# A reordered audio tower: new queues, banks and loads, own hidden buffers per step, one-pass norms, stores in two pieces

## Chip, cores and metric

The kernel runs on all 8 cores of one Trainium2 chip (trn2), two dies of four cores. Each core takes 4 of the 32 batch rows and talks to no other. The metric is the device time of one execution, in microseconds, of the slowest core; lower is better.

## The reference

For each batch row of 250 frames with 128 features:

```python
xq, kq = sign(x), sign(kernel)                       # +1 / -1
h = (conv1d_valid(xq, kq, taps=3) + bias - mean) * rsqrt(var + 1e-3) + beta   # [248, 64]
z = layernorm(h)
a = layernorm(z) * g1 + b1                           # ln1
q, k, v = split(a @ qkv_w + qkv_b)
p = softmax(q @ k.T + rel_bias) * scale              # one head, 248 x 248
h = h + layernorm((p @ v) @ proj_w + proj_b) * g2 + b2
x = layernorm(h)
score = x @ Wg.T + bg                                # 8 experts, the best 2 by softmax
h = h + sum_e combine[e] * (relu(x @ W1[e].T + b1[e]) @ W2[e].T + b2[e])      # 64 -> 256 -> 64
```

All experts are computed for all rows; combine is zero for those not chosen.

## The kernel before

Each core holds 4 rows of 248 positions, a row as two tiles of 124 positions (NJ = 2, T = 124). Five engines have each a queue written out by hand as a list of named steps, and a step waits on semaphores for what it reads. Engines work in order: a step that waits holds up all that stand behind it on its engine. The 8 PSUM banks are handed from product to product in the order of the lists in BANKS; `free(name)` on TensorE waits until the product before it in the bank was drained.

- Loads. SyncE issues chan, four loads of x (one per row), rowp (row parameters for 128 partitions), two halves of w1 by partition (512 KB each), w2. ScalarE issues part and the two pieces of hankel (the relative bias, 112 and 12 partitions).
- Opening. VectorE makes signs (sign), TensorE convolves (conv, shift), VectorE scales out of PSUM (conv_out) and takes statistics (stats, moments, variance); GpSimd makes the power -0.5 (power) and h + b2 (residual, needs rowp). ScalarE subtracts the mean (centre_in, L555, two passes per row) and VectorE multiplies (normalise_in, L775).
- Attention, for each row: z_T, keys, values, scores (two tiles i of a row), the custom VectorE operation that adds the bias and takes the minimum (scores_out), exps on ScalarE, prob_T, attend. ScalarE copies most of the products out of PSUM (`..._out`). Between them ScalarE and GpSimd split w1 into a high and a low part (w1_high, w1_low), 8 chunks.
- The attention output is normalised (gain, add_attention), and the experts' input is normalised on VectorE: centre_ffn (L769), x_high (L823, rounded to the matmul's type), x_low (L831, the rest, two passes), then x_T.
- Experts, in three steps of 1, 2 and 1 rows. Per step 16 first-layer products w1(n) of two matmuls each (L438, L439), n from 0 to 47; each is drained by a relu on ScalarE or VectorE into hid; 8 second-layer halves (w2, w2_last, L452) make the products y0 to y10 and last0 to last3. VectorE weighs them (weigh, weigh_last) with the combine weights, GpSimd adds (add_products, add_last), TensorE transposes the sum into out (out_all, out_first, out_last), VectorE adds h (finish, L922), SyncE stores (store, L284).
- Combine weights of a step go comb_T (TensorE), comb_T_out (ScalarE), then SyncE writes them to DRAM (c_dram, L273), waits for it, and loads them back spread over 64 partitions in four loads (cbc, L279); the first two serve pairs 0 and 1, the last two pairs 2 and 3.
- `warm=` puts idle bf16 matmuls of 256 columns (L307) before a step on TensorE, after its bank's wait and before its other waits: 28 at the start, 4 to 6 at the steps of the opening, 2 at nearly every step of attention. hid has 16 buffers shared by the three steps, so a relu also waits until the step before has read its buffer (`wait_step_before`).

## Time and profile before

| | |
|---|---|
| median of 3 runs | 77.45 us (76.98 to 77.49) |
| the profiled execution | 77.43 us |
| its span on cores 0 to 7 | 75.2, 73.8, 73.1, 74.0, 74.4, 75.1, 75.1, 74.9 us |
| TensorE matmul, weight load | busy 68.5 us (91%), 51.9 us (69%) |
| VectorE, ScalarE, GpSimd | busy 46.0 us (61%), 35.4 us (47%), 24.4 us (32%) |
| DMA | 5.08 MB, mean 68 GB/s |

The span runs from the first to the last instruction or transfer of a core. Records of one engine overlap by some 0.1 us where it works without a gap, so the distance from start to start is shorter than a record.

### The profile page before, as it was taken

What the parts mean: (1) busy time and instruction counts of PE and PEld (TensorE: products, weight loads), DVE (VectorE), ACT (ScalarE), POOL (GpSimd) and SP (SyncE); (2) the same over time, 40 slices, a digit from 0 to 9 for tenths busy, and PEclk for the clock granted to TensorE, in tenths of its full rate; (3) what the DMA queues carried; (4) which work ended last, traced back from release to release, by engine and by line L of the source; (5) the groups of instructions that cost most, each with busy time, mean ns of one, the idle gap of its engine ahead of it and who ended that gap; (6) DMA issues with size and microseconds to landing.
All of it is one profiled execution on the core that took longest, in us unless ns stands there. A gap on an engine that the chain in (4) does not pass through costs nothing.

```text
span 75.2 us, 1683 instructions; the slowest of 8 cores (73.1 to 75.2 us)
## 1 busy us (share of the span) xinstructions
PE 68.5 (91%) x507; PEld 51.9 (69%) x507; DVE 46.0 (61%) x230; ACT 35.4 (47%) x100; POOL 24.4 (32%) x41
## 2 busy tenths in 40 slices
PE   5995999992999999999999999999999999999900
PEld 4783778871888889889777797544873369965900
DVE  4207731960232677999998499967546378965510
ACT  0701014344688689448937499921593006930000
POOL 2120008592600377763433030030510478003300
PEclk9999999999999999999999999999999999999999
DMA  1895498951000000000000004413890154100021
GB/s 10 215 194 122 91 230 209 211 102 44 0 4 0 0 4 9 0 0 0 0 0 0 0 17 108 130 41 98 227 207 13 51 151 88 22 0 0 1 60 40
DMA packets 4253, 5.08 MB, mean 68 GB/s; under 512 B 1497, under 2 KB 3990, under 8 KB 4118
## 3 DMA queue, kind: packets, MB, share of 16 engines
q1 hardware_dynamic: 3950, 4.59, 26.9%
q10 hardware_dynamic: 296, 0.40, 2.0%
q8 instruction: 4, 0.07, 0.5%
q14 instruction: 3, 0.02, 0.1%
HBM read 4.70 MB, written 0.29 MB: 66 GB/s over the span
## 4 chain that ended last, share of the span: by engine, by line
PE 70%; DMA 18%; SPq 4%; ACT 1%; issue 1%; DVE 0%
PE bank L452 19%; DMA w_raw<-in_w1T 18%; PE bank L438 11%; PE bank L439 10%; PE bank L307 9%; PE bank L379 4%; PE bank L397 4%; PE bank L386 2%; SPq L268 2%; PE bank L481 2%; PE bank L364 2%; PE bank L371 2%; PE bank L407 1%; PE bank L417 1%; SPq L291 1%
## 5 line engine op out<-in xcount | busy, mean ns | idle before, releaser
L307 PE MATMUL bank<-const-bfloat16-1.0 128*128 128x256 bf16 x128 | 22.1, 289 | 2.1 <-ACT kk L529 1.4
L595 ACT ACTIVATE hid<-bank,part 128x248 f32<-128x248 f32 (+1 forms) x32 | 15.9, 538 | 8.2 <-PE bank L439 7.8
L307 PEld LDWEIGHTS bank<-const-bfloat16-1.0 128*128 128x128 bf16 x128 | 12.2, 106 | 6.6 <-ACT kk L529 1.6
L452 PE MATMUL bank<-hid,w_sb 128*64 128x248 f32 (+1 forms) x104 | 15.2, 428 | 0.0
L438 PE MATMUL bank<-xT,w_hi 128*128 128x256 f32 (+1 forms) x48 | 14.6, 330 | 0.0
L439 PE MATMUL bank<-xT,w_lo 128*128 128x256 f32 (+1 forms) x48 | 14.0, 316 | 0.0
L620 POOL TENSOR_TENSOR rstd<-vin,half 124x2 f32<-124x2 f32 x12 | 8.3, 704 | 10.8 <-DVE vin L763 8.4
L452 PEld LDWEIGHTS bank<-hid,w_sb 128*64 128x64 f32 x104 | 6.6, 136 | 6.4 <-issue 3.0
L438 PEld LDWEIGHTS bank<-xT,w_hi 128*128 128x128 f32 x48 | 9.0, 188 | 1.2 <-issue 0.4
L898 DVE TENSOR_SCALAR hid<-bank,part 128x248 f32<-128x248 f32 (+1 forms) x16 | 8.7, 553 | 1.1 <-PE bank L439 1.0
L439 PEld LDWEIGHTS bank<-xT,w_lo 128*128 128x128 f32 x48 | 9.0, 188 | 0.4
L635 POOL TENSOR_TENSOR w_lo<-w_raw,w_hi 128x256 fp32r<-128x256 f32 x8 | 5.8, 732 | 6.5 <-ACT w_hi L547 6.5
L907 DVE SCALAR_TENSOR_TENSOR prod<-bank,part,cbc 128x248 f32<-128x248 f32 (+1 forms) x9 | 4.9, 558 | 4.4 <-PE bank L452 3.5
L649 POOL TENSOR_TENSOR acc<-prod 128x248 f32<-128x248 f32 (+1 forms) x3 | 2.7, 886 | 13.6 <-DVE prod L907 13.6
L785 DVE CUSTOM_DVE_ANT_0 s_sb<-bank,hankel 124x248 f32<-124x248 f32 x8 | 3.3, 410 | 5.5 <-PE bank L379 5.5
L379 PE MATMUL bank<-kk,zT 65*124 65x248 f32 x16 | 4.7, 371 | 0.0
L630 POOL TENSOR_TENSOR hb<-h,rowp 124x128 f32<-124x128 f32 x4 | 1.9, 466 | 7.7 <-DMA rowp<-in_by_row 7.3
L571 ACT ACTIVATE prob<-s_sb,smin 124x248 f32<-124x248 f32 x8 | 4.0, 499 | 0.8 <-DVE smin L785 0.7
L649 POOL TENSOR_TENSOR acc<-acc,prod 128x248 f32<-128x248 f32 (+1 forms) x3 | 2.7, 895 | 4.1 <-DVE prod L907 4.1
L547 ACT ACTIVATE w_hi<-w_raw 128x256 fp32r<-128x256 f32 x8 | 3.1, 408 | 1.9 <-DMA w_raw<-in_w1T 1.9
L397 PE MATMUL bank<-v,pT 124*124 124x64 f32 x32 | 3.9, 265 | 0.0
L529 ACT ACTIVATE pT<-bank 124x248 f32<-124x248 f32 x8 | 3.0, 379 | 1.7 <-PE bank L386 1.7
(103 smaller groups left out, 97.5 us busy)
## 6 DMA issues: line engine op xcount, KB each, us to landing
w_raw<-in_w1T SPq DMA_DIRECT2D x2, 512.0 KB, 12.2
cbc<-c_dram SPq DMA_DIRECT2D x8, 124.0 KB, 3.6
cbc<-c_dram SPq DMA_DIRECT2D x4, 248.0 KB, 5.0
w_sb<-in_w2T SPq DMA_DIRECT2D x1, 512.0 KB, 14.1
x_in<-in_x SPq DMA_DIRECT2D x4, 125.0 KB, 5.4
out<-o SPq DMA_DIRECT2D x4, 62.0 KB
part<-in_by_part ACTq DMA_DIRECT2D x1, 206.0 KB, 2.7
hankel<-in_table_rev ACTq DMA_DIRECT2D x1, 162.8 KB, 5.0
```

Source lines behind the costliest of these rows:

```text
L307: nc.tensor.matmul(ps[:, 0:256], idle[:, 0:128], idle, start=True, stop=True)
L379: fills(nc.tensor.matmul(ps[0:T, 0:SEQ], zT[:, b, j * T:(j + 1) * T], kk[b][:], start=True, stop=True), f"s{i}")
L397: last = nc.tensor.matmul(ps[0:T, j * C:(j + 1) * C], pT[b][:, k, j * T:(j + 1) * T], v[b][:, k, :], start=(k == 0), stop=(k == NJ - 1))
L438: nc.tensor.matmul(ps[:, 0:NW[s]], w1_hi[:, col:col + 128], xT[s][:], start=True, stop=False)
L439: fills(nc.tensor.matmul(ps[:, 0:NW[s]], w1_lo[:, col:col + 128], xT[s][:], start=False, stop=True), f"w1_{n}")
L452: last = nc.tensor.matmul(ps[C * e2:C * e2 + C, 0:cols.stop - cols.start], w2_sb[:, 2 * pair + e2, k, :], hid[2 * slot + e2][:, cols], sta ...
L595: drains(nc.scalar.activation(hid[2 * slot + e2][:, 0:N[s]], product(f"w1_{n}")[:, 0:N[s]], ACT.Relu, bias=b1_sb[:, 2 * expert + k:2 * exp ...
L620: nc.gpsimd.tensor_tensor(rstd[i][b][:], vin[i][b][:], half[:, 0:NJ], ALU.pow).then_inc(s_pow[i], 1)
L635: nc.gpsimd.tensor_tensor(w1_lo[:, cols], w1_raw[:, cols], w1_hi[:, cols].bitcast(F32), ALU.subtract).then_inc(s_w1l, 1)
L649: nc.gpsimd.tensor_tensor(acc[i][:], one[:], other[:], ALU.add).then_inc(s_acc, 1)
L898: drains(nc.vector.tensor_scalar(hid[2 * slot + e2][:, 0:N[s]], product(f"w1_{n}")[:, 0:N[s]], b1_sb[:, 2 * expert + k:2 * expert + k + 1] ...
L907: drains(nc.vector.scalar_tensor_tensor(prod[i][:], product(f"y{i}")[:, 0:N[s]], b2_sb[:, pair:pair + 1], cbc[s][:, pair, :], ALU.add, ALU ...
```

## The change

- New orders for the steps of all five engines and for the products in BANKS.
- Loads: x row 0 alone, rows 1 to 3 in one load with one semaphore (s_x); rowp moves from SyncE's queue to the end of ScalarE's; w1 in two halves by column with a semaphore each (four loads).
- hid has one buffer per first-layer product (48); wait_step_before is gone. A second-layer product is now issued whole (four matmuls).
- centre_in and centre_ffn are gone. One VectorE operation per tile subtracts the mean and multiplies (normalise); x_high is a copy and x_low a subtraction.
- Each store goes out in two pieces, 112 and 12 partitions; the order is 0, 1, 3, 2.
- 26 idle matmuls at the start and 8 more (before attn_weights, conv(1), keys(0)); none elsewhere.

```diff
-            for b in range(NB):
-                load_x(b)
-            sp.dma_start(rowp[:], by_row_in.partition_broadcast(128)).then_inc(s_row, 16)
-            for lo in (0, C):
-                sp.dma_start(w1_raw[lo:lo + C, :], w1T).then_inc(s_w1, 16)
+            sp.dma_start(x_in[:, 0, :], x[:, 0, :]).then_inc(s_x0, 16)
+            sp.dma_start(x_in[:, 1:NB, :], x[:, 1:NB, :]).then_inc(s_x, 16)
+            for i in range(W1_LOADS):
+                cols = slice(i * E * HID // W1_LOADS, (i + 1) * E * HID // W1_LOADS)
+                for lo in (0, C):
+                    sp.dma_start(w1_raw[lo:lo + C, cols], w1T[:, cols]).then_inc(s_w1[i], 16)
...
-                sp.dma_start(out_rows[b], o_sb[b][:]).then_inc(s_out, 16)
+                sp.dma_start(out_rows[b][0:HANKEL_ROWS], o_sb[b][0:HANKEL_ROWS]).then_inc(s_out, 16)
+                sp.dma_start(out_rows[b][HANKEL_ROWS:T], o_sb[b][HANKEL_ROWS:T]).then_inc(s_out, 16)
...
-        hid = [sb(f"hid{i}", [128, max(N)]) for i in range(2 * SLOTS)]
+        hid = [sb(f"hid{i}", [128, N[i // (2 * SLOTS)]]) for i in range(STEPS * 2 * SLOTS)]
...
+    "zT3 pT7 w1_5 w1_8 w1_15 w1_10 w1_20 w1_17 w1_22 y4 w1_28 y9 last3 out2".split(),
...
+            def normalise(i, b, dst):
+                dve.wait_ge(s_ag[i], b + 1)
+                dve.wait_ge(s_pow[i], b + 1)
+                for j in range(NJ):
+                    mean, inv_dev = moment(i, b, j)
+                    last = nc.vector.tensor_scalar(dst[:, j, :], ln_source(i, b)[:, j, :], mean, inv_dev,
+                                                   ALU.subtract, ALU.mult)
+                return last
...
             def x_high(b):
+                dve.wait_ge(s_xn, b + 1)
+                nc.vector.tensor_copy(xhl[b][:, :, 0:C], xn[b][:]).then_inc(s_hi, 1)
             def x_low(b):
+                nc.vector.tensor_tensor(xhl[b][:, :, C:2 * C], xn[b][:], xhl[b][:, :, 0:C].bitcast(F32), ALU.subtract
+                                        ).then_inc(s_lo, 1)
```

The new orders, TensorE first, then ScalarE, GpSimd and the start and end of VectorE:

```diff
+            qkv_weights(); attn_weights(warm=3); inv_rows(); conv(0); shift(0); conv(1, warm=4); shift(1); conv(3)
+            conv(2); shift(3); z_T(0); shift(2); keys(0, warm=1); values(0); z_T(1); scores(0); scores(1); values(1)
+            keys(1); z_T(2); prob_T(0); z_T(3); prob_T(1); scores(2); scores(3); keys(3); attend(0); keys(2)
+            prob_T(3); scores(6); values(2); scores(4); scores(5); prob_T(2); values(3); scores(7); attend(1)
+            prob_T(5); prob_T(4); prob_T(6); prob_T(7); attend(2); x_T(0); attend(3); gate(0); w1(5); w1(11); w1(9)
+            w1(7); w1(1); w1(8); w1(14); w1(2); w1(0); w1(6); w1(4); w1(13); x_T(1); w1(15); w1(12); w1(3); w2(1)
+            w1(10); x_T(2); w2(0); gate(1); w1(20); w1(18); w1(24); w1(16); w1(17); w1(26); w1(19); comb_T(0)
+            w1(27); w1(22); w1(21); x_T(3); w1(29); w2(4); comb_T(1); gate(2); w1(35); w1(47); w1(40); w1(41)
+            w1(45); w1(32); w1(39); w1(33); w1(44); w1(43); w1(34); w1(23); w1(38); w1(30); w2(8); w2(5); comb_T(2)
+            w1(31); w1(36); w1(37); w1(25); w1(46); w1(28); w2(2); w2(6); w2_last(2); w2(9); w1(42); w2_last(0)
+            w2(10); w2_last(1); out_all(0); w2_last(3); out_first(3); out_all(1); out_last(3); out_all(2)
...
+            qkv_weights_out(); inv_rows_out(); attn_weights_out(); z_T_out(0); keys_out(0); values_out(0)
+            z_T_out(1); exps(0); exps(1); keys_out(1); prob_T_out(0); z_T_out(3); z_T_out(2); prob_T_out(1)
+            values_out(1); w1_high(0); exps(2); exps(3); keys_out(3); w1_high(1); keys_out(2); prob_T_out(3)
+            w1_high(2); w1_high(3); w1_high(4); w1_high(5); values_out(2); prob_T_out(2); exps(4); exps(5); exps(6)
+            exps(7); prob_T_out(4); prob_T_out(5); prob_T_out(7); prob_T_out(6); values_out(3); w1_high(6)
+            w1_high(7); x_T_out(0); relu(5); relu(9); relu(7); relu(1); relu(14); relu(8); relu(2); relu(4)
+            x_T_out(1); relu(15); gate_exp(0); relu(3); relu(0); relu(13); x_T_out(2); relu(20); relu(24); relu(16)
+            relu(17); gate_exp(1); relu(19); relu(27); comb_T_out(0); relu(21); x_T_out(3); comb_T_out(1); relu(35)
...
+            bn_powers(); power(LN_IN, 0); residual(0); residual(1); power(LN_IN, 1); residual(2); residual(3)
+            power(LN_IN, 2); power(LN_IN, 3); w1_low(0); w1_low(1); power(LN_ATTN, 0); w1_low(2); w1_low(3)
...
+            bn_variance(); bn_bias_less_mean(); kernel_signs(); ln_matrix(); gate_weights(); bn_diagonals(); sign(0)
+            conv_out(0); sign(1); stats(LN_IN, 0); sign(2); moments(LN_IN, 0); sign(3); variance(LN_IN, 0)
+            conv_out(1); stats(LN_IN, 1); normalise_in(0); moments(LN_IN, 1); value_bias(); variance(LN_IN, 1)
...
+            gate_indices(2); relu(39); gate_one_hot(2); gate_difference(2); relu(43); gate_exp_sum(2); weigh(1)
+            weigh(0); relu(30); gate_p1(2); gate_p2(2); gate_parts(2); combine(2); weigh(4); weigh(5); relu(46)
+            relu(28); weigh(2); weigh(6); weigh_last(2); weigh(8); weigh(9); weigh_last(0); weigh(10); weigh_last(1)
+            finish(0); weigh_last(3); finish(1); finish(3); finish(2)
```

## Rows read from the trace of the kernel before

**Rows 1.** Span and mean granted clock of two of the cores.

```profile
core 0: 75.2 us, clock 1.000
...
core 5: 75.1 us, clock 0.990
```

**Rows 2.** The page: busy time, granted clock in 40 slices, chain by line, costliest group.

```profile
PE 68.5 (91%) x507; PEld 51.9 (69%) x507; DVE 46.0 (61%) x230; ACT 35.4 (47%) x100; POOL 24.4 (32%) x41
...
PEclk9999999999999999999999999999999999999999
...
PE bank L452 19%; DMA w_raw<-in_w1T 18%; PE bank L438 11%; PE bank L439 10%; PE bank L307 9%; PE bank L379 4%; PE bank L397 4%; PE bank L386 2%; SPq L268 2%; PE bank L481 2%; PE bank L364 2%; PE bank L371 2%; PE bank L407 1%; PE bank L417 1%; SPq L291 1%
...
L307 PE MATMUL bank<-const-bfloat16-1.0 128*128 128x256 bf16 x128 | 22.1, 289 | 2.1 <-ACT kk L529 1.4
```

**Rows 3.** Timeline of core 5, opening, VectorE and GpSimd: start, length, [idle before].

```profile
11.65 0.29 DVE L722 TENSOR_SCALAR xs<-x_in 128x250 bf16<-128x250 f32 x1 [0.15 <-DMA x_in<-in_x]
...
12.88 0.45 POOL L630 TENSOR_TENSOR hb<-h,rowp 124x128 f32<-124x128 f32 x1 [8.67 <-DMA rowp<-in_by_row]
...
14.11 0.47 DVE L775 TENSOR_TENSOR z<-centred,rstd 124x128 f32<-124x128 f32 x1
```

**Rows 4.** Chain of waits of core 5 in order of time: start, length, what.

```profile
4.82 13.15 DMA w_raw<-in_w1T
...
19.13 0.42 PE bank L379 x2
...
35.23 0.13 PE bank L438
```

**Rows 5.** Groups by line and form, core 0: count, busy us, mean ns, idle before.

```profile
L547 ACT ACTIVATE w_hi<-w_raw 128x256 fp32r<-128x256 f32 x8 | 3.1, 408 | 1.9 <-DMA w_raw<-in_w1T 1.9
...
L831 DVE SCALAR_TENSOR_TENSOR xhl<-centred,rstd,xhl 124x64 fp32r<-124x64 f32 x8 | 2.4, 341 | 0.0
...
L555 ACT ACTIVATE centred<-h,mv 124x64 f32<-124x64 f32 x8 | 2.3, 338 | 1.6 <-DVE mv L750 1.6
...
L704 DVE TENSOR_SCALAR lnW<-part,chan 65x65 f32<-65x65 f32 x1 | 0.2, 242 | 0.0
```

**Rows 6.** Timeline of core 0, ScalarE, late in attention.

```profile
33.58 0.38 ACT L529 ACTIVATE xT<-bank 128x248 fp32r<-128x248 f32 x1 [1.08 <-PE bank L407]
33.87 0.50 ACT L571 ACTIVATE prob<-s_sb,smin 124x248 f32<-124x248 f32 x1
...
34.46 0.50 ACT L571 ACTIVATE prob<-s_sb,smin 124x248 f32<-124x248 f32 x1
```

**Rows 7.** Chain of waits of core 0: attend(3), and the end.

```profile
37.77 0.82 PE bank L397 x8
...
71.53 0.29 DVE o L922
```

**Rows 8.** Timeline of core 0: SyncE's queue of combine writes and loads, and VectorE's wait.

```profile
42.40 0.34 SPq L273 DMA_DIRECT2D c_dram<-cT  x1
43.77 3.64 SPq L279 DMA_DIRECT2D cbc<-c_dram  x4
...
50.19 2.52 SPq L279 DMA_DIRECT2D cbc<-c_dram  x4
...
57.95 2.52 SPq L279 DMA_DIRECT2D cbc<-c_dram  x4
...
55.60 0.73 DVE L907 SCALAR_TENSOR_TENSOR prod<-bank,part,cbc 128x496 f32<-128x496 f32 x1 [0.95 <-DMA cbc<-c_dram]
```

**Rows 9.** Stretches: loads on core 0, the stores on core 6. Last: clock, DMA share, GB/s.

```profile
2.00:3.00 1.00, 1.00 (x7) 0.72 (x5) 0.00 (x0) 0.67 (x1) 0.00 (x0) 1.00 0.98 255
...
73.00:74.00 1.00, 0.00 (x0) 0.00 (x0) 0.00 (x0) 0.00 (x0) 0.00 (x0) 0.50 0.32 72
```

**Rows 10.** Stretches of core 0, L307 alone: TensorE matmuls and weight loads.

```profile
1.00:2.00 1.00, 1.00 (x6) 0.68 (x5) 1.00 0.30 32
...
4.00:5.00 1.00, 1.00 (x11) 0.89 (x9) 1.00 0.79 178
```

More of the change, by code:

```diff
@@ L197, in audio_tower @@
         s_pow = [sem(f"ln{i}_rstd_ready") for i in range(3)]
-        s_ctr = [sem(f"ln{i}_centred") for i in range(3)]
+        s_xn = sem("xn_ready")
         s_hb = sem("hb_ready")
@@ L500, in _ @@
             pe.wait_ge(s_chan, 16)
-            inv_rows(warm=4); conv(0, warm=4); shift(0); qkv_weights(warm=4); conv(1, warm=4); shift(1)
-            attn_weights(warm=4); conv(2, warm=4); shift(2); conv(3, warm=4); shift(3); z_T(0, warm=6)
-            keys(0, warm=6); values(0, warm=2); z_T(1, warm=2); scores(0, warm=2); scores(1, warm=2); z_T(2, warm=2)
-            keys(1, warm=2); values(1, warm=2); prob_T(0, warm=2); z_T(3, warm=2); prob_T(1, warm=2)
-            scores(2, warm=2); scores(3, warm=2); attend(0, warm=2); keys(2, warm=2); prob_T(2, warm=2)
@@ L931, in _ @@
-            normalise_in(2); scores_out(0); normalise_in(3); scores_out(1); scaled_eps(0); scores_out(2)
-            scores_out(3); stats(LN_ATTN, 0); moments(LN_ATTN, 0); scaled_eps(1); variance(LN_ATTN, 0); gain(0)
-            add_attention(0); scores_out(4); stats(LN_FFN, 0); scores_out(5); moments(LN_FFN, 0)
-            stats(LN_ATTN, 1); variance(LN_FFN, 0); centre_ffn(0); moments(LN_ATTN, 1); variance(LN_ATTN, 1)
-            gain(1); x_high(0); scaled_eps(2); x_low(0); add_attention(1); scores_out(6); stats(LN_FFN, 1)
@@ L936, in _ @@
-            scores_out(7); moments(LN_FFN, 1); stats(LN_ATTN, 2); variance(LN_FFN, 1); centre_ffn(1)
-            moments(LN_ATTN, 2); gate_first(0); scaled_eps(3); variance(LN_ATTN, 2); gain(2); x_high(1)
-            gate_sum(0); relu(2); x_low(1); add_attention(2); gate_largest(0); stats(LN_FFN, 2)
-            gate_difference(0); gate_indices(0); moments(LN_FFN, 2); gate_one_hot(0); variance(LN_FFN, 2)
-            centre_ffn(2); gate_exp_sum(0); stats(LN_ATTN, 3); gate_p1(0); moments(LN_ATTN, 3); gate_p2(0)
@@ L941, in _ @@
-            x_high(2); gate_parts(0); x_low(2); combine(0); variance(LN_ATTN, 3); gain(3); add_attention(3)
-            stats(LN_FFN, 3); gate_first(1); moments(LN_FFN, 3); gate_sum(1); centre_ffn(3); gate_largest(1)
-            variance(LN_FFN, 3); relu(13); gate_difference(1); gate_indices(1); relu(15); gate_exp_sum(1)
-            gate_one_hot(1); gate_p1(1); x_high(3); gate_p2(1); relu(18); gate_parts(1); x_low(3); combine(1)
-            relu(21); weigh(0); weigh(1); gate_first(2); gate_sum(2); gate_largest(2); weigh_last(0)
@@ new lines, in _ @@
+            conv_out(0); sign(1); stats(LN_IN, 0); sign(2); moments(LN_IN, 0); sign(3); variance(LN_IN, 0)
+            conv_out(1); stats(LN_IN, 1); normalise_in(0); moments(LN_IN, 1); value_bias(); variance(LN_IN, 1)
+            conv_out(3); conv_out(2); normalise_in(1); stats(LN_IN, 2); stats(LN_IN, 3); moments(LN_IN, 2)
+            moments(LN_IN, 3); variance(LN_IN, 2); variance(LN_IN, 3); scores_out(0); scores_out(1); normalise_in(2)
+            normalise_in(3); scaled_eps(0); scores_out(2); scores_out(3); stats(LN_ATTN, 0); scaled_eps(1)
@@ new lines, in _ @@
+            moments(LN_ATTN, 0); variance(LN_ATTN, 0); gain(0); scores_out(6); scores_out(4); add_attention(0)
+            scores_out(5); stats(LN_FFN, 0); moments(LN_FFN, 0); scores_out(7); variance(LN_FFN, 0); scaled_eps(2)
+            stats(LN_ATTN, 1); moments(LN_ATTN, 1); variance(LN_ATTN, 1); normalise_ffn(0); gain(1); scaled_eps(3)
+            x_high(0); x_low(0); add_attention(1); stats(LN_ATTN, 2); stats(LN_FFN, 1); moments(LN_ATTN, 2)
+            moments(LN_FFN, 1); variance(LN_ATTN, 2); gain(2); gate_first(0); variance(LN_FFN, 1); gate_sum(0)
@@ new lines, in _ @@
+            stats(LN_ATTN, 3); relu(11); moments(LN_ATTN, 3); add_attention(2); normalise_ffn(1); stats(LN_FFN, 2)
+            x_high(1); moments(LN_FFN, 2); x_low(1); variance(LN_FFN, 2); relu(6); gain(3); gate_largest(0)
+            normalise_ffn(2); gate_difference(0); x_high(2); gate_indices(0); x_low(2); gate_one_hot(0); relu(12)
+            relu(10); variance(LN_ATTN, 3); gate_exp_sum(0); gate_p1(0); gate_p2(0); gate_parts(0); combine(0)
+            add_attention(3); gate_first(1); stats(LN_FFN, 3); gate_sum(1); moments(LN_FFN, 3); relu(18)
```

158 lines of the change are left out of this document (47 added, 111 removed).

## The prediction

> **What bounds the kernel now.** I read the eight cores first. The time is that of the slowest, and cores 0 and 5 end within 0.1 us of each other [rows 1]. The span is 75.2 us of an execution of 77.43 us, so 2.2 us lie around it; the median of the three runs is 77.45, so the sum can be made on the profiled execution. The page's busy lines say that TensorE is the candidate (68.5 of 75.2 us), VectorE comes second at 61% [rows 2]. But the costliest single group is L307, the idle matmuls: 128 of them, 22.1 us of records [rows 2]. So "TensorE is busy" does not mean that its own work bounds. The chain of waits separates the stages; I follow core 5, which has both of the opening's delays:
>
> - Opening, up to the first score matmul at 19.13 us [rows 4]. The third late row of x reaches VectorE at 11.65, the power for row 0 sits on GpSimd behind a residual add that waited 8.67 us for the row parameters, and so z of row 0 starts at 14.11 [rows 3]. Then ScalarE, in order, stands at the first w1_high until the w1 load lands at 17.97, and the keys of row 0 leave behind it; the first score matmul is at 19.13 [rows 4].
> - Attention, 19.13 to the first w1 matmul at 35.23 [rows 4]: 16.1 us. TensorE shows no gap, but its chain is threaded with pairs of idle matmuls; L307 is 9% of core 0's chain, 6.6 us, nearly all of it here [rows 2].
> - Experts, 35.23 to the last matmul's end at 71.5: 36.3 us, TensorE almost without a gap [rows 4, 7].
> - Tail, 71.5 to 75.2: VectorE's last add at 71.53, and the stores [rows 7].
>
> **Opening, part by part.** x rows 1 to 3 become one load issued second; rowp goes to ScalarE's queue, behind the hankel loads, which holds up nothing that ScalarE needs before about 6 us. The bytes ahead of x's end are the same plus rowp's 116.5 KB, and the issue is some 0.9 us earlier, so I let the last x land at 11.0 instead of 11.6 on a late core. New on VectorE: sign(1) stands ahead of stats(LN_IN, 0) and waits for all of x, so everything queued behind it waits too, and row 0's norm with it. From 11.0, with VectorE's steps from start to start as on the timeline of before: three signs at 0.2, stats 0.28, moments 0.16, variance 0.1 to 12.2; the power now goes first on GpSimd (0.7) to 12.9; conv_out(1) and stats(1) fit in between; normalise_in(0) 12.95 to 13.3. z_T, its eviction, keys with one idle matmul, values and z_T(1) (0.2, 0.4, 0.6, 0.4, 0.2 with their hand-overs) bring the first score matmul to 15.3. w1 is now first touched by ScalarE after values_out(1), some 4 us later in its order, long after its first half lands; rowp's wait stands behind the power. Against 19.13 that is -3.8 us. On a core with early x it is more, but the slowest core counts.
>
> **Norms in one pass.** Two ScalarE passes of 338 ns per row go; VectorE's one 0.2 us pass for z becomes two per-partition passes of at most 0.24 each (nearest row: 242 ns for 65x65 with a column operand). For the experts' input, 0.2 + 0.2 + two of 0.2 (L831; its mean of 341 holds one of 786, beside a w1_low on GpSimd, so 0.28 each and 0.2 from start to start) become 0.34 + 0.14 + 0.2 [rows 5]. VectorE changes by 0.1 us a row either way: nothing, under TensorE and ScalarE. ScalarE has 2.3 us less to do, nearly all of it before the first exponential.
>
> **Attention.** All pairs of idle matmuls go; TensorE's own work is then 10 us, so something else is next. I sum ScalarE from the first exponential: 8 x 0.59, 3 keys, 2 zT and 3 values at 0.2 to 0.28, 8 probability evictions at 0.28, 8 w1_high at 0.33 (records of 0.41 that overlap), in all 11.4 us [rows 5, 6]; the first starts 1.05 us after the first score matmul, x_T_out(0) adds 0.3. Before, the same list had gaps before most of its members, as 1.08 us at x_T_out(0) [rows 6]. Following the hand-overs of the new order I find one stretch, about 0.8 us around exps(2), where ScalarE waits for VectorE. So x_T_out(0) ends 13.5 us after the first score, gate(0) passes, and w1(5) starts at 13.9 against 16.1: -2.2 us. attend(3) and two prob_T, which stood after w1(0), lie before it now, which the next sum credits. VectorE needs 7.7 us for all up to x_low(0): covered. The deferred w1_low pieces on GpSimd put power(LN_ATTN, 0) behind w1_low(1), which waits for the second w1_high; who waits is add_attention(0), then scores_out(5); that costs ScalarE nothing as long as it has w1_high(2) to (5) to do, 1.3 us, and 1 us if not.
>
> **Experts.** Of the 36.3 us, 0.6 are idle matmuls, 0.2 a prob_T and 0.82 attend(3) [rows 7]: 34.7 us stay, 1.8 of them small hand-overs (counted from the pieces of that chain, 32 w1 at 0.24 and 16 at 0.455, second layer 0.88 narrow and 1.74 wide, the rest 4.2, they are 32.9). The own hid buffers take away only waits that were already met. Relus are 15 on VectorE and 33 on ScalarE against 16 and 32: nothing. What is new is the combine chain on SyncE. comb_T_out(0) stands behind relu(19) and relu(27) and leaves near 11.9 after w1(5), where it stood 7 us after w1(0). The queue then needs the write (1.4 us), 3.6 us for four issues, and the next write queues behind that data; I get the first issue of cbc(1) at 19.0. In the trace the first pair of these loads was landed 5.4 us after that issue (50.19, wait over at 55.60), and cbc(2) was issued 7.8 us after cbc(1) (57.95) [rows 8]. So weigh(4) can start at 24.4. Bank 4 holds y4 and then w1_28, and TensorE arrives at w1(28) at 22.95: it waits 2.2 us, and relu(28), w2(6) and all behind it with it. cbc(2) then lands at 31.0 and 32.9; weigh(10), two or three GpSimd adds at 0.7 and out_all(2) follow: TensorE ends 36.5 after w1(5). Against 36.3: +0.2, the gain of the removed 1.6 us spent on this chain.
>
> **Stores.** While the four stores flow alone, the DMA engines are 0.32 busy at 72 GB/s; loads over 128 partitions reach 0.98 and 255 GB/s [rows 9]. The last store is landed 3.7 us after the last matmul, behind two others. In pieces of 112 and 12 partitions the data should take 0.3 us each instead of 0.9. Last matmul to add 0.3, two issues 0.55, landing 1.4 (the bare write of the first combine, 42.40 to 43.77 [rows 8]): 2.4 us, with queueing. -1.3 us. From below: two more issues with no faster data would cost +0.5. The Trainium skill (DMA: Bandwidth & Descriptors, "Why a DMA increments its semaphore by 16 and not by 1") says that a queue uses the largest number of engines up to 16 that divides the partition count, which gives 4 for 124 and 16 for 112; the 0.32 above is near 4 of 16, so the trace agrees. Without the rule the tail would stay 3.7 and the sum 71.8.
>
> **Sum.** 77.4 - 3.8 - 2.2 + 0.2 - 1.3 = 70.3; hand-overs that I passed over in the opening (some ten at 0.02 to 0.05 us) make it 70.5.
>
> **Rivals.**
> - The combine chain is off the path (cbc(1) lands by the time of w1(28)): -2.2, 68.3 us. For it: my issue times of the four loads are from one core, where two of them were slow (3.64 us against 2.5 for the later four). Against it: the rows of step 2 before show the same data queue.
> - The clock falls in the opening or in parts of attention. For it: on core 6 the granted clock stood at 0.50 by 73.0, some 1.5 us after the last matmul [rows 9]; the change leaves TensorE with nothing from about 8.6 us to the last x on a late core, 2.4 us, and at three quarters busy after that. Against it: on core 0 the granted clock stayed full in every slice, that of the w1 stall too [rows 2]. At the kernel's start idle matmuls pass at 6 per us, and three microseconds later at 11 [rows 10], a factor near two. Half rate (1.2 GHz) from 11 us over the serial path conv, z_T, keys, scores costs 1.5 us, and as much again once in attention, less what ScalarE hides: +2, 72.5 us. The Trainium skill (TensorE: Matmul & The Clock Gate, "Why this matters for your kernels") warns against gaps of TensorE in mid-kernel for this reason; by it this case is the one to expect on late cores.
> - Slower: the clock stays at 1.2 GHz through all of attention, because TensorE never gets dense enough. Its 10 us of work become 20 and it bounds there: 20 instead of 13.9, with the opening's 1.5 that is +7.6: 78.1 us. It decides from 7 us at the lower level's price on; the half-busy tail of core 6 is its only row.
> - Attention does not shorten, because the norm chain over VectorE and GpSimd to x_low(1), x_low(2) or the scores_out behind add_attention paces it as before: 16.1 instead of 13.9, 72.7 us.
>
> **How the numbers follow.** Forecast case 0.42, clock in parts 0.30, combine chain off the path 0.13, attention not shortened 0.08, slower 0.07. Predicted 70.5. The low end is the case without the combine chain, 68.0; the high end takes in clock and attention cases with their spread, 74.0. Within 1% of 77.45, about what a measurement of this kernel can tell from no change, there is only a mixture of clock case and missed gains: 0.05. Faster 0.88, slower 0.07.
>
> **What would show it.** In the changed kernel: first score matmul near 15 us on the late cores, and sign(1) waiting for x (opening); no wait of ScalarE over 0.5 us between the second exponential and x_T_out(0), w1(5) near 29 us (attention); weigh(4) waiting for cbc about 4 us and TensorE about 2 us at the matmul of w1(28) (combine chain); the last store landed 2.4 us after the last matmul at well over 100 GB/s (stores). Granted clock under 1.00 between 8 and 30 us, or zT, kk and score matmuls at twice their length, would make the prediction wrong, as would a wait for data of x beyond 12 us.

## The result: 87.1 us, slower by 12%

The changed kernel takes 87.05 us (median of 6 runs, 86.55 to 89.11) against 77.47 us on the same chip; the ratio is 1.124, with a 95% interval of 1.118 to 1.129. The profiled execution took 86.55 us. Executions slowed by a lower clock on one die or on a few cores are left out of the comparisons; where only one other is left, its time stands without an interval.

First the cores of the changed kernel, to be read beside [rows 1]:

```profile
core 0: 82.3 us, clock 0.785
core 1: 84.3 us, clock 0.783
...
core 7: 80.6 us, clock 0.806
```

All eight are long, and all eight have lost a fifth of TensorE's clock. The page of core 1, beside [rows 2]:

```profile
PE 74.2 (88%) x413; PEld 56.3 (67%) x413; DVE 45.4 (54%) x233; ACT 33.3 (39%) x93; POOL 24.3 (29%) x41
...
PEclk9999955555555555555559999999999999999995
```

TensorE has 94 idle matmuls fewer and is busy 5.7 us longer. The clock row says when: from the sixth slice to the twenty-first it is half. Stretches of core 1 (columns: length, busy time with instructions of PE, PEld, DVE, ACT, POOL, then granted clock, DMA share, GB/s):

```profile
7.00:9.00 2.00, 1.54 (x14) 1.04 (x13) 0.29 (x1) 0.33 (x2) 0.00 (x0) 1.00 0.94 211
9.00:11.00 2.00, 0.57 (x7) 0.47 (x5) 0.88 (x7) 0.00 (x0) 0.00 (x0) 0.81 1.02 215
11.00:13.00 2.00, 2.00 (x16) 1.71 (x15) 1.04 (x7) 0.31 (x1) 1.57 (x3) 0.50 1.02 188
...
21.00:41.00 20.00, 20.00 (x82) 17.71 (x81) 8.75 (x55) 10.94 (x37) 8.42 (x12) 0.50 0.01 1
...
43.00:45.00 2.00, 2.00 (x14) 2.00 (x14) 1.16 (x10) 1.61 (x5) 0.69 (x1) 0.65 0.04 8
45.00:49.00 4.00, 4.00 (x34) 2.78 (x32) 3.72 (x23) 3.02 (x9) 0.58 (x1) 1.00 0.00 0
```

TensorE was busy 0.57 of the 2 us from 9 to 11, fell to 1.2 GHz (0.50), and stayed there for 30 us in which its records leave no gap at all; it came back only 3.8 us into the w1 products (2.4 to 3.8 us over the eight cores). That the records leave no gap says little about speed, as the ends of matmul records are modelled. What TensorE waited for around the fall, from the timeline of core 1:

```profile
10.12 0.29 DVE L691 TENSOR_SCALAR xs<-x_in 128x250 bf16<-128x250 f32 x1 [1.67 <-DMA x_in<-in_x]
...
10.56 0.81 PE L333 MATMUL bank<-kq,xs 128*124 128x64 bf16 x6 [1.43 <-DVE xs L691]
...
11.50 0.31 ACT L522 ACTIVATE vW<-bank,rowp 65x64 f32<-65x64 f32 x1 [3.97 <-DMA rowp<-in_by_row]
```

and of core 4, where x was in time; the first line is a stretch, as above:

```profile
12.00:13.00 1.00, 0.00 (x0) 0.00 (x0) 0.16 (x3) 0.00 (x0) 0.00 (x0) 0.63 0.97 247
...
13.40 0.31 ACT L522 ACTIVATE vW<-bank,rowp 65x64 f32<-65x64 f32 x1 [4.92 <-DMA rowp<-in_by_row]
...
13.77 0.62 PE L346 MATMUL bank<-part,z 124*64 124x124 f32 x2 [1.78 <-ACT vW L522]
```

On core 1 the clock fell in the wait for the joint load of x, which had 4 idle matmuls to cover it. On core 4 TensorE stood for rowp on its new queue, as the eviction of vW waits for it and z_T(0) waits for vW; but that wait began at 12.0 us and the clock fell at 12.3, so most of the wait came after the fall. On cores 0, 2 and 6 the clock had fallen at 9.2 to 9.4 us, before TensorE stood for the last x at all. Core 0:

```profile
7.23 0.51 PE L296 MATMUL bank<-const-bfloat16-1.0 128*128 128x256 bf16 x3 [0.48 <-ACT qkvT L510]
...
9.65 1.03 PE L296 MATMUL bank<-const-bfloat16-1.0 128*128 128x256 bf16 x4 [0.46 <-DVE h L697]
```

```profile
9.00:10.00 1.00, 0.54 (x4) 0.28 (x3) 0.29 (x1) 0.00 (x0) 0.00 (x0) 0.64 1.12 236
```

On seven of the eight cores TensorE had not stood for more than 0.5 us at once, from the fifth microsecond on, when the clock fell (at 9.2 to 12.3 us). So no single long wait explains the fall there; it came in an opening with many short ones.

The first w1 matmul of core 1 starts at 40.63; the chain of waits, which counts a matmul from the end of the one before, has it at 40.78. It puts the trips of the combine weights and the last add at:

```profile
40.78 0.41 PE bank L427
...
54.15 1.38 DMA c_dram<-cT
55.55 0.63 SPq L269
...
58.13 4.43 DMA c_dram<-cT
62.58 0.57 SPq L269
63.20 4.93 DMA cbc<-c_dram
68.15 0.75 DVE prod L873
68.94 0.49 PE bank L427
...
80.58 0.29 DVE o L888
```

The first score matmul is at 17.57. The tail on SyncE's queue, beside [rows 7]:

```profile
80.04 0.43 SPq L274 DMA_DIRECT2D out<-o  x1
80.50 0.48 SPq L275 DMA_DIRECT2D out<-o  x1
81.03 0.39 SPq L274 DMA_DIRECT2D out<-o  x1
81.47 0.48 SPq L275 DMA_DIRECT2D out<-o  x1
81.99 0.39 SPq L274 DMA_DIRECT2D out<-o  x1
82.43 0.48 SPq L275 DMA_DIRECT2D out<-o  x1
```

So on core 1, forecast in brackets: opening 17.6 (15.3), attention 23.1 (13.9), experts 39.9 (36.5), tail 3.8 (2.4), around the span 2.2 (2.2); 86.6 in all against 70.3.

The data of the stores did get faster. Stretches of 0.2 us while a store flows, first of core 0 before, then of core 1 of the changed kernel (last: clock, DMA share, GB/s):

```profile
73.40:73.60 0.20, 0.00 (x0) 0.00 (x0) 0.00 (x0) 0.00 (x0) 0.00 (x0) 1.00 0.32 70
...
82.00:82.20 0.20, 0.00 (x0) 0.00 (x0) 0.00 (x0) 0.00 (x0) 0.00 (x0) 0.50 0.81 177
```

They flow in bursts now, with little in between, because each store waits for its two issues.

### The profile page after: what moved, and what is told of

The parts are those of the page before. It is cut to its first block, busy times and chain, and to the rows that moved or that the text cites. A ratio compares the mean times of both kernels' runs of the same rounds, so it can differ in the third digit from the quotient of the medians.

```text
span 84.3 us, 1484 instructions; the slowest of 8 cores (80.6 to 84.3 us)
## 1 busy us (share of the span) xinstructions
PE 74.2 (88%) x413; PEld 56.3 (67%) x413; DVE 45.4 (54%) x233; ACT 33.3 (39%) x93; POOL 24.3 (29%) x41
## 4 chain that ended last, share of the span: by engine, by line
PE 62%; DMA 23%; SPq 4%; ACT 4%; DVE 2%; issue 1%
PE bank L440 12%; DMA x_in<-in_x 10%; PE bank L368 8%; PE bank L386 8%; DMA c_dram<-cT 7%; DMA cbc<-c_dram 6%; PE bank L427 6%; PE bank L428 4%; PE bank L375 4%; PE bank L353 4%; SPq L269 4%; ACT hid L565 4%; PE bank L360 3%; PE bank L333 3%; PE bank L339 3%; PE bank L346 2%
## 5 line engine op out<-in xcount | busy, mean ns | idle before, releaser
L427 PE MATMUL bank<-xT,w_hi 128*128 128x256 f32 (+1 forms) x48 | 16.5, 361 | 2.4 <-DVE prod L873 2.4
L428 PE MATMUL bank<-xT,w_lo 128*128 128x256 f32 (+1 forms) x48 | 15.5, 339 | 0.0
L427 PEld LDWEIGHTS bank<-xT,w_hi 128*128 128x128 f32 x48 | 10.3, 215 | 4.2 <-DVE prod L873 2.6
L368 PE MATMUL bank<-kk,zT 65*124 65x248 f32 x16 | 7.8, 632 | 0.0
L386 PEld LDWEIGHTS bank<-v,pT 124*124 124x124 f32 x32 | 7.3, 326 | 0.8 <-ACT pT L510 0.4
L296 PE MATMUL bank<-const-bfloat16-1.0 128*128 128x256 bf16 x34 | 5.8, 330 | 1.7 <-PEq L955 0.8
L386 PE MATMUL bank<-v,pT 124*124 124x64 f32 x32 | 7.3, 408 | 0.0
L296 PEld LDWEIGHTS bank<-const-bfloat16-1.0 128*128 128x128 bf16 x34 | 3.7, 116 | 3.2 <-issue 0.7
L368 PEld LDWEIGHTS bank<-kk,zT 65*124 65x124 f32 x16 | 4.6, 328 | 0.5
L360 PEld LDWEIGHTS bank<-vW,zT 65*124 65x124 f32 x16 | 4.2, 328 | 0.6 <-DVE h L697 0.2
```

The source lines that it names most:

```text
L296: nc.tensor.matmul(ps[:, 0:256], idle[:, 0:128], idle, start=True, stop=True)
L360: last = nc.tensor.matmul(ps[0:T, j * C:(j + 1) * C], zT[:, b, j * T:(j + 1) * T], vW[:], start=True, stop=True)
L368: fills(nc.tensor.matmul(ps[0:T, 0:SEQ], zT[:, b, j * T:(j + 1) * T], kk[b][:], start=True, stop=True), f"s{i}")
L386: last = nc.tensor.matmul(ps[0:T, j * C:(j + 1) * C], pT[b][:, k, j * T:(j + 1) * T], v[b][:, k, :], start=(k == 0), stop=(k == NJ - 1))
L427: nc.tensor.matmul(ps[:, 0:NW[s]], w1_hi[:, col:col + 128], xT[s][:], start=True, stop=False)
L428: fills(nc.tensor.matmul(ps[:, 0:NW[s]], w1_lo[:, col:col + 128], xT[s][:], start=False, stop=True), f"w1_{n}")
```

## The experiments

"Attention" below is the time from the first score matmul to the first w1 matmul, "experts" from there to the end of the last matmul. The kernel before has 16.0 on every core and 36.5 to 37.1. The changed kernel has 23.1 on every core and 37.2 to 40.9. The runs were spread over several chips; each ratio is against the kernel before on the same chip.

**1. Idle matmuls back in attention and opening of the changed kernel.**

```diff
-inv_rows(); conv(0); ... conv(3) ... z_T(0); keys(0, warm=1); ... scores(0); scores(1); ...
+inv_rows(warm=4); conv(0, warm=4); ... conv(3, warm=4) ... z_T(0, warm=6); keys(0, warm=6); ... scores(0, warm=2); ...
```

> The changed kernel with idle matmuls put back: 2 before every product of attention from the first scores on, 4 to 6 at the products of the opening, as before; all else as changed. Clock theory (TensorE fell to 1.2 GHz for want of the idle matmuls, and all else of the change is sound): granted clock 1.00 from 5 us to the end of TensorE's work on every core, attention from first scores to first w1 some 16 us instead of 23, 74 to 76 us in all. Order theory (the new orders are slow in themselves): clock back at 1.00 but above 80 us.

81.3 us, from one execution (the others took 80.6 to 86.7; the trace is of the one of 80.6). The clock was full through opening and attention on all cores, so of the loss of 9.6 us some 5.8 are the clock, by this one execution. The clock theory's mechanism holds and its 74 to 76 us do not; a time above 80 with the clock back is what the order theory said. Attention took 17.7 us, not 16. What else is left shows in the waits of TensorE on core 0:

```profile
PE bank L427 <- DVE prod L873: 2.6, 1, 2.6
```

That is w1(28) behind y4's weigh(4), which waits for cbc(1). On cores 0 and 3 the clock fell once more in that wait.

**2. The kernel before without its attention pairs.**

```diff
-scores(0, warm=2); scores(1, warm=2); ... scores(7, warm=2)
+scores(0); scores(1); ... scores(7)
```

> The kernel before without its pairs of idle matmuls from the first scores on; the opening's stay. Clock theory: the granted clock falls to 0.50 within some microseconds of the first scores and returns only in the experts' matmuls; 84 to 88 us. Order theory, or if the fall needs the late x of the changed opening: the clock stays and the time falls with the 6 us of idle matmuls to about 73 us.

76.5 and 77.2 us, the time of neither theory. Attention shortened to 14.1 to 15.0 us, but the clock fell on all cores for some microseconds around 30 us and the experts took 37.1 to 38.2, so that little came out of it. With the opening's idle matmuls in place it did not fall at the start, and no execution looked like the changed kernel. So the order before, too, cannot hold its clock through attention without the pairs.

**3. The changed kernel with a warmed opening only.**

```diff
-inv_rows(); conv(0); shift(0); conv(1, warm=4); ... z_T(0); shift(2); keys(0, warm=1); values(0); z_T(1)
+inv_rows(warm=4); conv(0, warm=4); shift(0); conv(1, warm=16); ... z_T(0, warm=6); ... keys(0, warm=6); values(0, warm=2); z_T(1, warm=2)
```

> The changed kernel with idle matmuls in the opening alone (16 before conv(1), across the wait for x; 4 to 6 at the others), none from the first scores on. If attention's own matmuls cannot hold the clock: it is at 1.00 until about 15 to 20 us, then 0.50 until the experts' matmuls; 83 to 87 us. If the fall came from the wait for x and a warm TensorE holds itself: 1.00 throughout, 71 to 74 us.

81.3 us from one execution (the others to 83.1, of which this is the trace), between the two forecasts. Stretches of core 5, then of core 0:

```profile
22.00:26.00 4.00, 4.00 (x28) 3.20 (x27) 2.68 (x15) 4.00 (x17) 2.29 (x4) 1.00 0.00 0
...
32.00:34.00 2.00, 1.55 (x13) 1.34 (x13) 2.00 (x16) 0.62 (x2) 0.97 (x2) 1.00 0.03 8
```

```profile
22.00:26.00 4.00, 4.00 (x27) 3.25 (x26) 2.42 (x14) 4.00 (x17) 1.82 (x3) 1.00 0.00 0
...
30.00:32.00 2.00, 1.47 (x12) 1.18 (x10) 1.97 (x8) 1.60 (x6) 1.67 (x3) 1.00 0.00 0
32.00:34.00 2.00, 2.00 (x11) 1.91 (x11) 2.00 (x13) 0.38 (x1) 0.97 (x3) 0.51 0.03 8
```

The same order, in which TensorE came to the first scores at 2.4 GHz, keeps that clock through attention without one idle matmul on core 5 and loses it on core 0 at 32 us, behind 2 us with gaps (1.47 of 2 us busy). Core 4 lost it at 31.6 us. On the six cores with the full clock up to w1 attention took 14.6 to 14.8 us. But four of those six lost it at 33.8 to 34.4 us, around the first w1 products; only cores 2 and 5 kept it there. So the forecast's 13.9 was nearly right for the order; what it lacked was the clock.

**4. The kernel before with stores in two pieces.**

```diff
-sp.dma_start(out_rows[b], o_sb[b][:]).then_inc(s_out, 16)
+sp.dma_start(out_rows[b][0:112], o_sb[b][0:112]).then_inc(s_out, 16)
+sp.dma_start(out_rows[b][112:T], o_sb[b][112:T]).then_inc(s_out, 16)
```

> The kernel before with each store in pieces of 112 and 12 partitions. If 124 partitions use few DMA engines and 112 use all: the end comes 2.4 us after the last matmul instead of 3.7, 76.2 us against 77.4. If the pieces only add issues: 77.4 to 77.9 us.

76.92 us, ratio 0.990 (0.985 to 0.995): 0.8 us, faster as forecast in kind. The tail shrank from 3.7 us to 2.95 on half of the cores and 3.2 on the others, and the DMA share during a store rose to 0.85 at 186 GB/s (core 0, 71.2 to 71.4 us).

**5. Only the gap ahead of conv(1) bridged, in the changed kernel.**

```diff
-conv(1, warm=4)
+conv(1, warm=16)
```

> The changed kernel with 16 idle matmuls instead of 4 ahead of conv(1), where TensorE stands and waits for the last x; nothing else. Theory A (what throws the clock down is this one gap, and a TensorE that kept its clock over it keeps it through most of attention, as it did in the kernel with a warmed opening): most cores show a granted clock of 0.9 and more between 12 and 35 us, the time falls from 87.1 to 82 to 84. Rival B (the whole opening is too sparse, the products between conv(1) and the first scores need their idle matmuls too): the clock falls some microseconds later, at the serial products z_T and keys, and the time stays at 85 to 87.

87.5 us, with 88.8 to 89.4 in three other executions; the trace is of the one of 89.4. Core 0:

```profile
14.00:16.00 2.00, 1.84 (x19) 1.32 (x18) 1.55 (x10) 0.00 (x0) 0.45 (x1) 1.00 0.38 107
16.00:18.00 2.00, 1.95 (x10) 1.58 (x11) 1.59 (x8) 0.74 (x2) 1.57 (x3) 0.70 0.01 2
18.00:20.00 2.00, 2.00 (x8) 1.64 (x8) 0.84 (x10) 0.65 (x2) 1.27 (x2) 0.50 0.00 0
20.00:24.00 4.00, 4.00 (x17) 3.27 (x16) 1.68 (x9) 2.82 (x11) 0.08 (x1) 0.50 0.02 6
```

The clock was full at 14 to 16 us and fell at the serial products z_T and keys. It had already been at 1.2 GHz from 10.0 to 13.4 us, having fallen just as the added idle matmuls began, and so on three other cores; the remaining four kept it up to 13.9 to 14.4. Theory A is refuted: bridging the gap at x alone is not enough. Which of the opening's other idle matmuls are needed is not shown.

Two of those four cores show what the new opening does with the clock full nearly to its end. Core 3, whose clock was 1.00 up to 14 us, with the last sign and the first scores:

```profile
10.57 0.25 DVE L691 TENSOR_SCALAR xs<-x_in 128x250 bf16<-128x250 f32 x1
...
15.65 1.86 PE L368 MATMUL bank<-kk,zT 65*124 65x248 f32 x4
```

Core 4 came to the first scores at 15.35, with its last sign at 9.70.

**6. Experiment 1 with the trip through DRAM out of the chain.**

```diff
-sp.wait_ge(s_cw[s], 16)
-src = c_dram[s].rearrange("(r e) n -> e r n", e=2)[e2, pairs]
+src = w1T[0:E, 0:N[s]].rearrange("(r e) n -> e r n", e=2)[e2, pairs]   # issued behind the load of w2
```

The combine weights are written to DRAM and not read back; rows of w1 stand in their place, so this kernel leaves the right weighting out.

> The changed kernel with idle matmuls in opening and attention, and the combine weights' way through DRAM taken out of the chain: the write stays, but the spread loads read rows of w1 from DRAM behind the load of w2, so that weigh waits only for second-layer products. The output's expert part is then weighted with wrong numbers. Theory A (what is left against the kernel before, some 3.5 us, is the wait for the second step's combine weights at w1(28), and the fall of the clock that follows it): 76 to 78 us, no wait of TensorE over 0.5 us at w1(28), no core with a clock under 0.97 in the experts' stage. Rival B (the new order of attention and experts costs it): 79.5 to 81.5 us, w1(28) without a wait but TensorE's end as late after the first w1 as before the edit.

77.02 us, ratio 0.987 (0.980 to 0.993), every core with a clock of 0.988 and more, experts 35.0 to 35.6 us, no wait of TensorE on a product's weights. So the trip costs experiment 1 some 4.3 us (between chips; 4.4 to 4.9 us against experiment 7 on the same chip). The write of the second step, with no loads ahead of it, landed in 1.4 us, where it took 4.4 in the changed kernel:

```profile
c_dram<-cT SPq DMA_DIRECT2D x1, 15.5 KB, 1.4
```

Attention is 17.7 us here: the pairs at nearly every step cost 3 us over the 14.7 of experiment 3.

**7. Experiment 1 with w1_28 in the bank of w1_31.**

```diff
-"... w1_22 y4 w1_28 y9 last3 out2"    "... w1_0 y0 w1_31"       weigh(4); weigh(5); relu(46); relu(28)
+"... w1_22 y4 y9 last3 out2"          "... w1_0 y0 w1_31 w1_28"  relu(28); weigh(4); weigh(5); relu(46)
```

> The changed kernel with idle matmuls in opening and attention; w1_28 goes into the bank of w1_31 instead of behind y4, and relu(28) goes ahead of weigh(4) on VectorE. The trip through DRAM is as late as before. Theory A (half of the loss is that w1(28), y2 and y6 stand behind the wait for weigh(4) although they need no combine weights): TensorE does 2 to 3 us of work inside the wait, 78.5 to 80 us. Rival B (VectorE and the banks of y4 and y9 wait for the same weights, so the work that is pulled forward only makes the next wait longer): 80.5 to 82 us, with the wait now at y9 or last2.

Ratio 1.047 (1.036 to 1.057), 81.4 and 81.9 us: nothing gained, rival B. In the trace (80.9 us) TensorE no longer stands at w1(28), and the chain of core 5 goes over the third trip instead:

```profile
57.73 4.80 DMA c_dram<-cT
```

**8. The kernel before with the trip taken out.** The edit of experiment 6.

> Control: the kernel before with the same bypass (the combine weights are written, nothing waits for them; the spread loads read rows of w1 behind the load of w2, so the experts are weighted with wrong numbers). Theory A (in the order before, the trip through DRAM is hidden, but for 0.9 us of VectorE that TensorE does not feel): within 0.5 us of the kernel before, 77.0 to 77.9. Rival B (the trip bounds the end of the kernel before too): 75 to 76.5 us.

Ratio 1.019 (1.010 to 1.028), neither theory. Seven cores have spans of 73.0 to 75.5 us against 73.1 to 75.2: the trip is hidden in the old order, as theory A said, and the longer time is that of single cores. The profiled execution (88.0 us) has core 2 at 85.8 us with a clock of 0.858, at 1.2 GHz from 10.2 us on. TensorE had stood 2.0 us there, up to 7.78, behind the late first row of x, as on core 6 of experiment 17; the early loads of 2 MB are new, and no run isolates them.

**9. The loads alone.** The load part of the diff on the kernel before.

> The kernel before with the loads of the change alone: x row 0, rows 1 to 3 in one load, rowp at the end of ScalarE's queue, w1 in two halves by column; no step moved. Theory A (the opening was held up by the fourth issue of x, by rowp and by the whole w1 ahead of the first keys): first score matmul at 17 to 18 us instead of 19.0, time 76.0 to 76.8. Rival B (the bytes ahead of the last x and of w1 are what counts, and rowp now shares the engines with x): first scores within 0.4 us of 19.0, time within 0.4 us of the kernel before.

Ratio 1.000 (0.996 to 1.005): rival B. Core 6 of its profile (an execution of 82.0 us) is the changed kernel in small; its signs and its clock:

```profile
12.48 0.28 DVE L724 TENSOR_SCALAR xs<-x_in 128x250 bf16<-128x250 f32 x1
```

```profile
10.00:12.00 2.00, 0.87 (x10) 0.62 (x8) 1.04 (x8) 0.04 (x1) 0.00 (x0) 1.00 1.08 240
12.00:14.00 2.00, 2.00 (x13) 1.30 (x13) 1.64 (x10) 0.41 (x3) 0.96 (x2) 0.65 1.02 178
```

Its last sign was at 12.48, the clock fell and the core took 79.8 us; the other seven, with last signs at 9.99 to 12.10, kept it and took 73.5 to 75.3. TensorE had stood 1.1 us for x on core 6, up to 11.37. That length does not decide it: on core 7 it stood 1.6 us, up to 8.32, and the clock stayed.

**10. One-pass norms and own hid buffers on the kernel before.**

> The kernel before with the one-pass norms (no centre step on ScalarE or VectorE, two passes per row with two per-partition operands) and with the own hid buffers for every step; all other steps in their old order. Theory A (neither is on the path): within 0.4 us of the kernel before. Rival B (the per-partition passes are slower on VectorE, above all beside a w1_low on GpSimd, and VectorE paces attention at places): 0.5 to 1 us slower.

Ratio 1.007 (1.002 to 1.011), 0.5 us slower: rival B, though small.

**11. Opening reordered on the kernel before** (loads, power(0) first, w1_high later, stores in pieces).

```diff
-bn_powers(); residual(0); power(LN_IN, 0)      centre_in(2); w1_high(0); keys_out(0); ...; w1_high(1); exps(0)
+bn_powers(); power(LN_IN, 0); residual(0)      centre_in(2); keys_out(0); ...; w1_high(0); exps(0); exps(1); w1_high(1)
```

> The kernel before with the loads of the change, power(0) of the first norm ahead of residual(0) on GpSimd, the first two w1_high steps on ScalarE behind z_T_out(1) and behind exps(1), and the stores in two pieces; all idle matmuls kept. Theory A (the opening's gain was real and only the loss of the clock hid it): first score matmul at 16.5 to 17.5 us, with the stores' 0.8 the time is 73.8 to 75.2. Rival B (attention takes up what the opening gains, because w1_high, ScalarE and the idle matmuls then meet later steps): 75.5 to 76.7, of which the stores alone are 76.7.

77.2 us in one execution and 81.2 to 83.1 in three in which a core lost its clock; inconclusive as a time. In the trace (82.0 us) the first scores are at 18.1 to 18.9 us on the seven cores that kept their clock, not at 16.5 to 17.5: x landed for the last sign at 10.9 to 11.8, and 7 us of serial work with its idle matmuls follow.

**12. All parts but the orders.**

> The kernel before with every part of the change but the orders and the idle matmuls: loads, one-pass norms, own hid buffers, stores in two pieces. Theory A (the parts are worth the stores' 0.8 us and the loads' 1 us at most, and all of the loss lies in the orders and in the idle matmuls taken out): 75.5 to 76.7. Rival B (a part of the loss comes with the norms or with rowp behind ScalarE's queue): over 77.5.

Ratio 1.003 (0.999 to 1.007), at 77.4 to 77.9 us about where rival B put it: the stores' 0.8 us is eaten by the norms, with attention at 16.5 us as in experiment 10. All of the 12% lies in the orders and the idle matmuls taken out.

**13. Experiment 7 with the three trips started earlier.**

```diff
-gate(1); w1(20); w1(18); ... w1(19); comb_T(0); ... w1(29); w2(4); comb_T(1); ... w2(8); w2(5); comb_T(2)
+gate(1); w1(20); comb_T(0); w1(18); ... w1(19); ... w1(29); comb_T(1); w2(4); ... w2(8); comb_T(2); w2(5)
```

> The changed kernel with idle matmuls in opening and attention, with w1_28 in the bank of w1_31 and relu(28) ahead of weigh(4), and with the three combine trips started earlier: comb_T(0) behind w1(20), comb_T(1) ahead of w2(4), comb_T(2) between w2(8) and w2(5), comb_T_out(0) ahead of relu(20); nothing is left out. Theory A (the trips were late because comb_T and its copy stood behind first-layer products): the first write leaves 3 to 4 us earlier, TensorE waits less than 0.5 us for combine weights, 77.0 to 78.0 us, as with the trip taken out. Rival B (the queue is the limit: each write lands only behind the loads of the trip before, so the third trip stays late): 79 to 80.5 us, with the wait now before the last products of step 2.

The products cT0 and cT1 also moved to another bank, and comb_T_out(0) went ahead of relu(20). 79.17 us, ratio 1.016 (1.012 to 1.020). 2 us better than experiments 1 and 7, but 1.2 over theory A's range and in rival B's. B's wait is not there, 0.2 us are left of it; instead TensorE stands 1.0 us in all at comb_T(1) and comb_T(2), for which VectorE has not finished the weights.

**14. The same with idle matmuls only in the opening and in six late steps of attention.**

```diff
-prob_T(5); prob_T(4); prob_T(6); prob_T(7); attend(2); ...; attend(3)
+prob_T(5, warm=2); prob_T(4, warm=2); prob_T(6, warm=2); prob_T(7, warm=2); attend(2, warm=2); ...; attend(3, warm=2)
```

> As the run before, but idle matmuls only in the opening (16 ahead of conv(1)) and two each ahead of prob_T(4) to (7), attend(2) and attend(3), the stretch in which the clock fell on two cores of the kernel with a warmed opening. Theory A (at full clock the new attention takes 14.6 to 15 us and the experts 35.3): 17.9 + 14.9 + 35.3 + 3.7 + 2.2 = 74.0, range 73.5 to 75. Rival B (a TensorE without idle matmuls in attention loses its clock on some core in nearly every execution, and the slowest core sets the time): 76 to 80, with a granted clock of 0.50 for some microseconds on single cores between 20 and 36 us.

The opening is that of experiment 3, with 16 idle matmuls ahead of conv(1). 77.56 us, ratio 0.995 (0.992 to 0.998), not the 74.0 of theory A. Attention 14.8 us on all eight cores with the clock at 0.984 and more; the attention part of theory A holds, the experts' did not: 37.5 us, not 35.3.

**15. The same with two store queues.**

```diff
-combine_out(2); store(0); store(1); store(3); store(2)
+combine_out(2); store(0); store(3)     # stores 1 and 2 at the end of ScalarE's list
```

> As the run before, with the stores of rows 1 and 2 issued by ScalarE and those of rows 0 and 3 by SyncE. Theory A (after the last add the pieces of two stores stand in line on SyncE, 0.9 us for each store's two issues): 0.4 to 0.9 us faster than the run before, 73.2 to 73.6. Rival B (the last store's own issue and landing are the tail, the others are out of the way): within 0.3 us of it.

76.59 us, ratio 0.984 (0.981 to 0.987), 1.0 us from the queue alone, a little more than forecast; the tail is 2.6 to 2.8 us instead of 3.35 to 3.7.

**16. comb_T(1) back behind w2(4), weigh(0) behind combine(2).**

> As the version with two store queues (76.6 us), with comb_T(1) back behind w2(4) and weigh(0) behind combine(2) on VectorE. Theory A (TensorE stood 0.6 and 0.9 us at comb_T(1) and comb_T(2) while VectorE finished the weights, and the trips have that much slack): 75.3 to 75.8 us. Rival B (each trip starts later by as much, and its loads then hold up weigh(4) or weigh(8)): 76.3 to 77.

76.27 us, ratio 0.981 (0.975 to 0.988), the fastest version, 75.95 to 76.36 in six executions. The gain over experiment 15 is smaller than theory A's; of the waits of TensorE in attention and experts these two bear on it (core 5):

```profile
PE bank L413 <- DVE comb L861: 0.8, 1, 0.8
PE bank L440 <- DVE prod L877: 0.2, 1, 0.2
```

Experts still take 37.1 to 38.1 us; 1 us of the 2 over experiment 6 is in these waits, the other is not located.

**17. The kernel before with stores in pieces, row 2's on ScalarE.**

> The kernel before with the stores in two pieces, row 2's issued by ScalarE, nothing else. Theory A (the tail is the issue time of the pieces on SyncE, 0.9 us a store): 0.4 to 0.9 us faster than the 76.9 of the pieces on one queue, 76.0 to 76.5, so the orders are worth the rest of the best version's gain. Rival B (only the last store's landing counts): 76.7 to 77.1.

Ratio 0.988 (0.978 to 0.998), with the compared executions at 76.3, 76.5 and 77.4 and the others up to 84.1. Beside the 0.990 of experiment 4 the second queue shows no gain here. The best executions are level with experiment 16, so an advantage of the repaired orders over the old ones with the same tail is not shown. The difference is in how often a core loses its clock: none did in the 27 executions of experiments 13 to 16, while here and in the kernel before some do. Core 6 of the trace (84.1 us; span of the core 81.9) fell to 1.2 GHz at 8.6 us, behind the late first row of x, whose sign holds up what TensorE waits for:

```profile
7.94 0.29 DVE L725 TENSOR_SCALAR xs<-x_in 128x250 bf16<-128x250 f32 x1 [3.62 <-DMA x_in<-in_x]
...
8.57 0.67 PE L321 MATMUL bank<-diag_inv,ones 64*124 64x64 f32 x2 [2.00 <-DVE diag_inv L693]
```

## Why the prediction was wrong

The step that failed is the weighing of the clock under "Rivals": in the sum the clock had no term, and all 94 idle matmuls taken out were counted as pure gain. The prediction had the row (0.50 on core 6 in the tail) and the gap (nothing from 8.6 us to the last x), and gave "stays at 1.2 GHz through all of attention" 0.07. In the runs TensorE worked at 1.2 GHz from 9.2 to 12.3 us on, up to 42.0 to 44.4, on all eight cores. The argument against, full clock in every slice of core 0 [rows 2], was no evidence: those slices had the 128 idle matmuls in them, most of which the change takes out.

The prediction also had a warning against gaps of TensorE in mid-kernel, of the Trainium skill (TensorE: Matmul & The Clock Gate, "Why this matters for your kernels"). Experiments 1 and 3 agree with it: with idle matmuls back in the opening's gaps the clock was 1.00 from 6.5 us at the latest to the first scores on all cores. That this gap at x was the one to watch was too narrow: most cores fell without it, and bridging it (experiment 5) did not help.

Point by point:

- Opening, 15.3 forecast, 17.6 measured (16.3 to 17.8 by core). The last x came in time (its sign at 10.93 on core 1); the serial steps behind it were at half speed. With a full clock and all idle matmuls it was 17.1 to 19.3. Nearest to the forecast are cores 3 and 4 of experiment 5, at 15.65 and 15.35; but there 5.1 and 5.65 us lie between the last sign and the first scores, the last 1.4 at half speed, where the forecast had 3.9 (from 11.4 to 15.3). So its hand-overs were 0.5 to 1 us short as well (an estimate from these rows), and the whole -3.8 is not shown by any run. Putting rowp on ScalarE's queue "holds up nothing" was wrong: vW's eviction waited 3.97 us on core 1 and 4.92 on core 4, and there TensorE with it.
- Attention, 13.9 forecast, 23.1 measured. At full clock 14.6 to 14.8, so the hand-overs were summed 0.8 us short and the clock is the other 8.4. The rival given 0.07 had the mechanism, TensorE at half speed as the bound of the stage; its size, 10 us doubled, was short too: 23.1 us are 11.5 at full speed.
- Combine chain. Kind and place right: the waits at w1(28) and weigh(4) are there, TensorE's 2.4 us against 2.2. Its size was not: weigh(4) came 27.5 us after the first w1 (24.4 forecast), and the end 39.9 after it, not 36.5. The first write left 1.6 us late, after slow w1 products (3.8 us at 0.50); the four issues were 1.0 us shorter than forecast; and the write of c_dram(1) took 4.43 us behind the data of cbc(0), where the forecast left 2.1 and where experiment 6, without those loads, has 1.4. The trace of before had such a price: its third write, issued at 53.11 us right behind cbc(1), was landed when cbc(2) was issued at 57.95 [rows 8]. The gain of the removed spacers was spent on this and more: 4.3 us at full clock.
- Norms and hid, nothing forecast: +0.5 us. A pair of normalise passes took 0.52 to 0.88 us in the changed kernel and up to 1.10 in experiment 10, where the prediction had at most two of 0.24.
- Stores, -1.3 forecast: -0.8 in the old order (experiment 4), 0 in the new one. The landing was as forecast (last issue 82.9, end 84.3, so 1.4 us), but three stores become ready within 0.9 us and each takes 0.9 us to issue in two pieces. "Two issues 0.55" was the failed term. The data part was right. The rule of the Trainium skill on which it rests (DMA: Bandwidth & Descriptors, "Why a DMA increments its semaphore by 16 and not by 1") works out at 16 engines for 112 partitions and 4 for 124; the traces agree, with a DMA share of 0.81 while the large piece flows against 0.32 for a whole store before.

The loss therefore is clock (5.8 us by the one execution of experiment 1, with the idle matmuls' own 3 us already paid in it) and combine trip (4.3 us by experiment 6). Together they are 10.1 us for a loss of 9.6; the two come from different chips. Open are the second microsecond of the experts' stage and what it is in the opening that throws the clock down, as neither x nor rowp explains it on most cores.

## What to carry to other kernels

Before taking idle matmuls out, read the granted clock as a result of them: a full clock in the trace of a warmed kernel says nothing of the kernel without them. Keep them through the opening to where the products are dense, and thin them out inside a stage that a TensorE at full clock enters: behind a warmed opening six pairs held the clock of attention on all cores (experiment 14), where the old order had 28. A fall may come from many short waits, so bridging the longest one need not be enough (experiment 5). When a product's result goes over DRAM, start the trip from the engine order first, and count each write behind the data of the trip before.
